# The front of a Trainium2 MLP kernel run once for each half of the tokens

### What is the reference?

```
x = u + mixer(layernorm(u))
    mixer(z) = butterfly(z @ W_b_rank @ W_b_state) @ W_c_rank @ W_c_model + D_vec * z
out = x + down(silu(gate(layernorm(x))) * up(layernorm(x)))
    u: 8192 x 2048 f32;  gate, up: 8192 x 2048;  down: 2048 x 8192
    weights: (int in 0..255 - 128) * scale of the row
```

### What does the change do?

The tokens of a core go through the front in two halves of 512. The input is laid out half by half and loaded so, with the first weight tiles between the halves. Passes, copies, statistics, spreads and scaling take a half as an argument; the PSUM is divided into eight halves of a bank pair. Once the first half's scales are there, a loop over 16 chunks runs `ymm`, gate and, five chunks later, up for the first half; the second half's casts, squares, passes and statistics stand inside this loop. A second loop does `ymm`, gate and up for the second half. Filler matmuls (`idle_work`) go from 3, 4, 6 and 8 in four places to 2 and 4. The butterfly over 256 state columns on 64 partitions becomes one over 128 columns on 128 partitions. The sums that the main loop's first unit needs (`x_sum`, `w_s1` to `w_s4`) stand in and behind the second loop on VectorE.

```diff
-    u_in = nc.dram_tensor("u_in", [D, T], F32, kind="ExternalInput")
+    u_in = nc.dram_tensor("u_in", [128, 2 * KC * H], F32, kind="ExternalInput")
...
     bank = [ctx.enter_context(nc.psum_tensor(f"bank{i}", [128, T], F32)) for i in range(4)]
-    PA, PQ, PX, PS = bank
-    Y = (PX, PS)
+    PX = bank[1]
+    B8 = [bank[i // 2][:, (i % 2) * H:(i % 2 + 1) * H] for i in range(8)]
+    PAh, PQh = (B8[0], B8[5]), (B8[1], B8[7])
+    PG, PT, PE = (B8[6], B8[5]), (B8[0], B8[5]), (B8[4], B8[7])
+    R1, R2, RA = (B8[6], B8[5]), (B8[1], B8[7]), (B8[4], B8[5])
+    Y = (B8[1], B8[3])
+    GB = (B8[0], B8[5], B8[2], B8[7])
+    UB = (B8[4], B8[4], B8[6], B8[6])
...
-            for q in range(NX):
-                k0, k1 = x_chunk(q)
-                y.dma_start(x_v[:, k0:k1, :], u_v[:, k0:k1, :]).then_inc(x_in[q], 16)
-            for u in range(NR):
-                y.dma_start(raw_sb[u][:, :], w_d[u, :, :]).then_inc(raw_in[u], 16)
+            for hh in range(2):
+                for q in range(NX):
+                    k0, k1 = x_chunk(q)
+                    y.dma_start(x_v[:, hh, k0:k1, :], u_v[:, hh, k0:k1, :]).then_inc(x_in[NX * hh + q], 16)
+                if hh == 0:
+                    for u in range(NR):
+                        y.dma_start(raw_sb[u][:, :], w_d[u, :, :]).then_inc(raw_in[u], 16)
             for c in range(KC):
-                y.wait_ge(x_of(c), 16)
-                y.dma_start(out_v[:, c, :], xk(c)).then_inc(x1_st, 16)
-            y.dma_start(xs[:, :], u_v[:, 0, :]).then_inc(xs_in, 16)
+                y.wait_ge(x_of(0, c), 16)
+                y.wait_ge(x_of(1, c), 16)
+                y.dma_start(halves(out_v[:, c, :]), x_v[:, :, c, :]).then_inc(x1_st, 16)
+            y.dma_start(halves(xs[:, :]), u_v[:, :, 0, :]).then_inc(xs_in, 16)
...
+            q0, qo = wqf[:, 0:128], wqf[:, 128:256]
+            qs = (q0, q1_sb[:, :])
+
+            g.wait_ge(af_in, 16)
+            g.tensor_mul(q1_sb[:, :], q0, wqf[:, 288:289].to_broadcast([128, 128])).then_inc(bfly, 1)
+            g.tensor_mul(q2_sb[:, :], qo, wqf[:, 289:290].to_broadcast([128, 128])).then_inc(bfly, 1)
+            g.wait_ge(bfly, 2)
+            g.tensor_add(q1_sb[:, :], q1_sb[:, :], q2_sb[:, :]).then_inc(bfly, 1)
+
+
+            def butterfly(lvl):
+                a, b = 1 << (lvl - 1), 128 >> lvl
+
...
+                src, dst, tmp = v4(qs[lvl % 2]), v4(qs[(lvl + 1) % 2]), v4(q2_sb[:, :])
+                g.wait_ge(bfly, 3 * lvl)
+                g.tensor_mul(dst, src[:, :, 0:1, :].to_broadcast([128, a, 2, b]), fac(0)).then_inc(bfly, 1)
+                g.tensor_mul(tmp, src[:, :, 1:2, :].to_broadcast([128, a, 2, b]), fac(1)).then_inc(bfly, 1)
+                g.wait_ge(bfly, 3 * lvl + 2)
+                g.tensor_add(dst, dst, tmp).then_inc(bfly, 1)
+
+            for lvl in range(1, 8):
+                butterfly(lvl)
...
+            def pass_ac(hh, k):
+                i = KC * hh + k
+                t.wait_ge(x_cast, i + 1)
+                t.wait_ge(x_sq, i + 1)
+                for c in range(0, 96, 32):
+                    t.matmul(PAh[hh][c:c + 32, :], wa[:, k * 128 + c:k * 128 + c + 32],
+                             xlnk(k, hh), start=(k == 0), stop=(k == KC - 1))
+                t.matmul(PAh[hh][96:99, :], wc[:, k * 3:k * 3 + 3],
+                         xsq[:, (i % 8) * H:(i % 8 + 1) * H],
+                         start=(k == 0), stop=(k == KC - 1)).then_inc(ac_mm, 1)
+
+            def pass_b(hh, k):
+                t.matmul(PQh[hh], wb[:, k * 128:(k + 1) * 128], xlnk(k, hh),
+                         start=(k == 0), stop=(k == KC - 1))
+
...
+            def ymm(hh, k):
+                i = KC * hh + k
+                t.wait_ge(xu_done, i + 1)
...
+                if i >= 2:
+                    t.wait_ge(xln_done, i - 1)
+                lo, hi = half(hh)
+                t.matmul(Y[i % 2], t3c[0:97, k * 128:(k + 1) * 128], t3x[0:97, lo:hi],
+                         start=True, stop=False)
+                t.matmul(Y[i % 2], identh[:, :], xu[:, slot(k, 3, hh)],
+                         start=False, stop=True).then_inc(y_mm, 1)
+
+            def std(hh, k, u):
+                for i in (hh, hh + 2):
+                    b = (A11, A12, S3, A22)[2 * (i // 2) + k // NP]
+                    mm = t.matmul((GB, UB)[u][i], wk(u - 2, b, k % NP), xhk(k, hh),
                                   start=(k == 0), stop=(k == KC - 1))
-                mm.then_inc(b_mm, 1)
+                    if k == KC - 1:
+                        mm.then_inc((std_gate, std_up)[u], 1)
+                return mm
+
+            def gate(hh, k):
+                t.wait_ge(xln_done, KC * hh + k + 1)
...
+                std(hh, k, 0)
+
+            def up(hh, k):
...
+                if hh == 1 and k == 0:
+                    t.wait_ge(h_done, 2)
+                mm = std(hh, k, 1)
+                if hh == 1 and k == NP - 1:
+                    mm.then_inc(std_half, 1)
 
...
                 if k >= BK:
                     for kb in range(2 * (k - BK), 2 * (k - BK) + 2) if k < 8 else [k]:
-                        pass_b(kb)
+                        pass_b(0, kb)
...
+            rank(0)
+            turn_rows(0)
+            gram_g(0)
+            idle_work(B8[7], 2)
+            e_sums(0)
+            idle_work(B8[7], 4)
+            spread_r1(0)
+            for k in range(2):
+                pass_ac(1, k)
+                pass_b(1, k)
+            spread_r2(0)
+            spread_t3x(0)
+            for k in range(2, 5):
+                pass_ac(1, k)
+                pass_b(1, k)
+
+            late_passes = {1: (5, 6), 2: (7, 8), 3: (9, 10), 4: (11, 12), 5: (13, 14), 6: (15,)}
+            for k in range(KC + LAG):
+                if k < KC:
+                    ymm(0, k)
+                for kb in late_passes.get(k, ()):
+                    pass_ac(1, kb)
+                    pass_b(1, kb)
+                if 1 <= k <= KC:
+                    gate(0, k - 1)
+                if k >= LAG:
+                    up(0, k - LAG)
+                if k == 8:
+                    rank(1)
+                if k == 10:
+                    turn_rows(1)
+                    gram_g(1)
...
+                if k == 14:
+                    spread_r1(1)
+                if k == 17:
+                    spread_r2(1)
+                    spread_t3x(1)
+            for k in range(KC + LAG):
                 if k < KC:
-                    ymm(k)
-                if k >= 1:
-                    t.wait_ge(xln_done, k)
-                    if k == 1:
-                        t.wait_ge(conv0[0], 2)
-                        t.wait_ge(r2_cp, 2)
-                    if k == NP + 1:
-                        t.wait_ge(conv0[0], 4)
-                    std(k - 1, 0)
-            t.wait_ge(conv0[1], 4)
-            for k in range(KC):
-                mm = std(k, 1)
-                if k == NP - 1:
-                    mm.then_inc(std_half, 1)
+                    ymm(1, k)
+                if 1 <= k <= KC:
+                    gate(1, k - 1)
+                if k >= LAG:
+                    up(1, k - LAG)
...
+            p1_copy(0)
+            t3c_copy(0)
+            g2_copy(0)
+            t3c_copy(1)
+            rstd(0, 0)
+            square(1, 0)
+            r1_copy(0)
+            square(1, 1)
+            rstd(1, 0)
+            square(1, 2)
+            r2_copy(0)
+            t3x_copy(0)
+            square(1, 3)
+            square(1, 4)
             convert0(0, 0)
             convert0(0, 3)
...
+            early_cv = {2: (1, 0), 3: (1, 3), 5: (0, 1), 6: (0, 2), 8: (1, 1), 9: (1, 2)}
+            late_squares = {0: (5, 6), 1: (7, 8), 2: (9, 10), 3: (11, 12), 4: (13, 14), 5: (15,)}
+            for k in range(KC):
+                y_copy(0, k)
+                for kb in late_squares.get(k, ()):
+                    square(1, kb)
+                if k in early_cv:
+                    convert0(*early_cv[k])
+                if k == 6:
+                    p1_copy(1)
+                if k == 8:
+                    g2_copy(1)
+                if k == 12:
+                    rstd(0, 1)
+                if k == 14:
+                    r1_copy(1)
+            rstd(1, 1)
+            r2_copy(1)
+            t3x_copy(1)
+            for k in range(KC):
+                y_copy(1, k)
+                if k == 0:
+                    std_silus(0)
+                if k == 1:
+                    std_silus(2)
+                if k == 3:
+                    convert(0, 0)
+                if k == 5:
+                    convert(0, 2)
+                if k == 6:
+                    s.copy(zx[0:64, :], g2_sb[0:64, :]).then_inc(zx_cp, 1)
+                if k == 10:
+                    s.activation(zx[64:65, :], rows[0:1, :], AF.Identity, scale=-1.0).then_inc(zx_cp, 1)
+            std_silus(1)
+            std_silus(3)
...
+            row_copy(0)
+            e_product(0)
+            stats_rows(0)
+            stats_e(0)
+            cast(1, 0)
```

(271 more changed lines are left out.)

442 lines of the change are left out of this document (145 added, 297 removed).

### What did one profiled run look like?

How to read it: one execution, slowest core, us unless ns; L and a number is a source line. 1 busy time by engine, 2 the same in 40 slices (tenths; PEclk the granted TensorE clock), 3 DMA queues, 4 the chain that set the end, 5 groups by cost and what they waited for, 6 DMA issues and landing times.

```text
span 1235.7 us, 19064 instructions; the slowest of 8 cores (1233.7 to 1235.7 us)
## 1 busy us (share of the span) xinstructions
PE 1211.6 (98%) x6149; PEld 589.1 (48%) x6149; DVE 720.8 (58%) x1237; ACT 788.7 (64%) x910; POOL 97.0 (8%) x116
## 2 busy tenths in 40 slices
PE   4999999999999999999999999999999999999998
PEld 1344545544444555454444545544444554554443
DVE  7677777773236767765234665675233566667323
ACT  4696566666766666666767566566666656666672
POOL 8100000001110000000110000000111000000111
PEclk9899999999999999999999999999999999999999
DMA  8922333326775333333767111112767111111685
GB/s 282 337 70 66 98 86 83 105 53 119 131 145 104 88 95 89 85 86 85 126 130 139 50 53 34 52 37 55 145 118 142 34 53 40 47 52 35 120 150 106
DMA packets 33807, 121.25 MB, mean 98 GB/s; under 512 B 3968, under 2 KB 4176, under 8 KB 33712
## 3 DMA queue, kind: packets, MB, share of 16 engines
q0 software_dynamic: 11472, 41.24, 22.0%
q1 hardware_dynamic: 21792, 78.65, 19.9%
q10 hardware_dynamic: 448, 0.15, 0.1%
HBM read 69.97 MB, written 50.33 MB: 97 GB/s over the span
## 4 chain that ended last, share of the span: by engine, by line
PE 97%; DVE 1%; issue 1%; ACT 1%; DMA 1%; SPq 0%; DVEq 0%; ACTq 0%
PE bank L834 13%; PE bank L843 13%; PE bank L783 13%; PE bank L756 13%; PE bank L797 13%; PE bank L808 13%; PE bank L728 8%; PE bank L855 4%; PE bank L704 2%; PE bank L596 1%; PE bank L827 1%; DMA wcm_f<-wcmt_d 1%; PE bank L611 1%; PE bank L694 0%; PE bank L696 0%
## 5 line engine op out<-in xcount | busy, mean ns | idle before, releaser
L955 ACT ACTIVATE w<-raw,n 128x2048 f16<-128x2048 uint8 x188 | 377.4, 2008 | 0.0
L1369 DVE TENSOR_TENSOR ts<-bank,ts 128x512 f32<-128x512 f32 x62 | 42.9, 692 | 213.5 <-PE bank L834 213.4
L980 ACT COPY bank<-bank 128x512 f32<-128x512 f32 x94 | 53.8, 572 | 111.7 <-PE bank L756 111.4
L834 PE MATMUL bank<-xh,w 128*128 128x512 f16 x496 | 117.2, 379 | 0.0
L783 PE MATMUL bank<-xt,w 128*128 128x512 f16 x496 | 117.2, 379 | 0.0
L797 PE MATMUL bank<-xt,w 128*128 128x512 f16 x496 | 117.2, 379 | 0.0
L843 PE MATMUL bank<-xh,w 128*128 128x512 f16 x496 | 117.2, 379 | 0.0
L756 PE MATMUL bank<-xh,w 128*128 128x512 f16 x496 | 117.2, 379 | 0.0
L808 PE MATMUL bank<-xh,w 128*128 128x512 f16 x496 | 117.2, 379 | 0.0
L1255 DVE SCALAR_TENSOR_TENSOR hb<-bank,us_sb,sg_sb 128x512 bf16<-128x512 f32 x35 | 26.0, 750 | 144.9 <-PE bank L808 144.4
L1002 ACT COPY bank<-bank 128x512 f32<-128x512 f32 x94 | 53.8, 572 | 51.1 <-PE bank L797 51.1
(11 more groups left out here) (206 smaller groups left out, 1874.8 us busy)
## 6 DMA issues: line engine op xcount, KB each, us to landing
raw<-w_d SPq DMA_DIRECT2D x96, 512.0 KB, 3.5
out_d<-ts POOLq DMA_DIRECT2D x62, 512.0 KB, 7.6
out_d<-x_sb SPq DMA_DIRECT2D x16, 512.0 KB, 17.6
xs<-u_in SPq DMA_DIRECT2D x16, 512.0 KB, 4.5
out_d<-xs POOLq DMA_DIRECT2D x16, 512.0 KB, 5.5
x_sb<-u_in SPq DMA_DIRECT2D x6, 1024.0 KB, 18.7
x_sb<-u_in SPq DMA_DIRECT2D x4, 512.0 KB, 21.9
sg_sb<-out_d SPq DMA_DIRECT2D x2, 512.0 KB, 7.2
```

Source lines behind the costliest of these rows:

```text
L834: mm = t.matmul(BD, wk(n, S3, k), mv(T3, k), start=False, stop=(k == NP - 1), skip_group_check=True)
L955: s.activation(w_sb[(n + 2) % NW][:, b * WB:(b + 2) * WB], raw_sb[(n + 2) % NR][:, b * WB:(b + 2) * WB], AF.Identity, bias=n128[:, :]).the ...
L980: s.copy(BB, BA).then_inc(bb_seed, 1)
```

### How fast was the old version?

| | us |
|---|---|
| median of three runs | 1238.53 |
| lowest | 1238.03 |
| profiled execution, its own time | 1237.32 |
| its span, slowest core (others from 1233.7) | 1235.7 |
| TensorE matmuls busy (PE) | 1211.6 (98%) |
| ScalarE busy (ACT) | 788.7 (64%) |
| VectorE busy (DVE) | 720.8 (58%) |
| GpSimd busy (POOL) | 97.0 (8%) |

### What did the forecast say?

TensorE was taken to bound the kernel, busy 1211.6 of 1235.7 us. Main loop start 45 + 28 + 21 + 5 = 99 against 101.63; with narrower casts, 4 us off 1238.5: 1234.5 us, range 1228 to 1241.

### What happened to the run time?

Slower: a run takes 1.5% more time than it did.

The changed kernel takes 1256.55 us (median of four runs, 1255.57 to 1257.58) against 1238.28 us before (median of four, one of which took 1369.88): a ratio of 1.0151, 95% interval 1.0138 to 1.0163. It is 18.3 us slower; 1234.5 us had been forecast, in a range of 1228 to 1241. By the mean span of cores 0 to 3 it is 1252.7 us (four runs). The kernel before has 1234.0 us in its profiled execution, and 1234.2 and 1233.9 us in the two sets of runs in which the experiments were measured. The experiments are compared by that measure, since cores 4 to 7 had a lower clock in many of their runs, whatever the kernel; one run in which cores 0 to 3 had it is left out.

What follows compares the result with a forecast made beforehand.

Steps and rivals of the forecast that it cites:

- the shift of the loop's start: Main loop: TensorE never leaves the chain from 101.63 us on, so the change gains only by an earlier start, forecast 99.
- 2.6 us of waits: Kernel before, 58.00 to 86.79 us: some 120 matmuls need 26.2 us, the rest waits for ScalarE's copies and converts.
- the end of the first half's sums, 31 us forecast: Front of the changed kernel: the first half's sums should end near 31 us.
- the 14 us from there to the first gate matmul: From the first half's sums to the first gate matmul near 45 us: half-size chain, with squares, casts and two converts queued.
- some 4 us of the second half's sums: In the 14 us before the first gate matmul: the second half's sums fill some 4 us of TensorE's time.
- TensorE's work is the same, only cut into halves: Before the main loop: TensorE's work keeps its columns, 128 gate and up matmuls at 0.22 us; only waiting can go.
- 54 us for the two loops: First gate matmul at 45 us to main loop at 99: 28 for half one, 21 for half two, 5 added.
- 49 us of TensorE's work: In the two loops: about 28 us for the rest of half one and 21 us for half two.
- three of mutual waiting in the first loop: Rest of half one: 3 us added because ScalarE and VectorE have 25 to 28 us of work each there.
- two at the seam and behind: 2 us added for the seam between halves and the sums of whole inputs after the last copy.
- part of 2 us: Sums of whole inputs, now after the last copy: priced together with the seam at 2 us.
- The rival named in the prediction: Three engines coupled through PSUM halves and slots wait 0.5 us over 32 steps: 1246 us; no chance of its own given.

### Why was the prediction wrong?

**The main cause.** The change put the work of VectorE and ScalarE between TensorE's matmuls and left those two engines behind it, so that TensorE waits for them in more places than before. It is 18.5 us slower by the mean span of cores 0 to 3 (1252.7 against 1234.2), and up to the main loop's third unit TensorE is idle for 13.4 us more. The largest part that a run shows is VectorE's queue behind the last copy of the second half: with 4.7 us of work taken out of it the kernel took 1246.8 us, 5.9 less, and the 3.7 us that TensorE waits in the main loop's second unit became 0.4. The second is not of the halves at all: the D vector's 8 KB load was issued behind the state weights, and with it first again the kernel took 1248.7 us, 4.0 less. Those two edits, the passes of neighbouring chunks taken together and a second half without its own r2 (the scale of the second layer norm) gave 1242.0 us in one kernel, 10.7 less; the rest of the loss is read from the traces alone.

**Right only from the third unit on: what bounds the kernel.** It was said that the main loop is TensorE's, that the change leaves it alone and that its worth is the shift of the loop's start. From the third unit on nothing changed, and 12.2 of the loss stand at the first unit's start (111.9 against 99.7 us, medians of eight cores). The other 6 us were lost inside the loop's first two units. What there was to gain was also put a little high: from 58.00 to 86.79 us of the kernel before the forecast had 2.6 us of waits, where TensorE is idle for 1.95 us.

**Wrong: the end of the first half's sums, 31 us forecast, 35.5 measured.** The step that failed is the start: the change also issues the load of the state weights ahead of the D vector's, and that was not priced. VectorE's first product on the D vector ran at 9.00 us on core 1; with that load first it ran at 4.91, and the sums then ended at 31.5 us. The forecast gave no working for its 31 us, so that this fits it may be luck.

**Wrong: the 14 us from there to the first gate matmul.** They were 18.1 (35.5 to 53.5). The queued squares, casts and converts had been seen, and some 4 us of the second half's sums were to fill gaps. But TensorE takes its work in program order, and these passes stood in it ahead of the first chunk's matmuls, and two of them needed casts that VectorE took only after it had scaled that chunk. On the eight cores the first `ymm` matmul started 1.8 to 2.6 us after its chunk was scaled, and the first gate matmul 1.9 to 2.7 us after its chunk was copied; before the change it was 0.4 us each. That is about as much as the step was over; no run moved these passes, so it is read from the timelines and not tested. On core 1 the passes themselves waited 2.2 us for squares and 1.2 us for casts, which stood behind the first half's statistics and scaling in the queues of ScalarE and VectorE. On that core the granted clock was 0.50, the lower level (1.2 GHz), from 40 to 52 us, after TensorE had waited for ScalarE and VectorE between short matmuls from 36.6 us on; there a pass of each kind takes 1.09 us together instead of 0.65. The kernel before had such a stretch too (0.71 and 0.50 from 44 to 52 us), so only part of this is new. Taking the passes of neighbouring chunks together, in the same places, ended the sums 1.1 us earlier and the first gate matmul started no earlier.

**Wrong: that TensorE's work is the same, only cut into halves.** A half-size pass is not half the cost: 0.65 us for a half chunk, where two halves in a row took 1.08. That is 0.11 us for each half chunk, at most 3.5 us for 32. Putting the passes of neighbouring chunks together brought two half chunks back to 1.08 us, but the kernel became only 0.8 us faster, within the spread of its runs. Copies are dearer in halves as well: 2 x 586 ns against 1009.

**Wrong in size: 54 us for the two loops.** They took 58.4 (53.5 to 111.9). The forecast had 49 us of TensorE's work, three of mutual waiting in the first loop and two at the seam and behind. On core 1 the stretch is 57.4 us, 51.5 busy and 5.8 idle: the work is 2.5 us over the forecast, the waits 0.8. The waits also stand elsewhere, none up to 75 us, 1.0 us to 80 and 4.8 behind it; 3.4 us of them are for VectorE's scaled chunks and 2.0 for ScalarE's copies. Leaving out the second half's r2 statistics gained only 1.3 us; in that kernel's timeline ScalarE's table load (1.28 us) and a silu stand between two copies, and a gate matmul waits 1.45 us for the second. The Trainium skill, page "ScalarE: Activation LUTs", section "What ACT_TABLE_LOAD costs", gives 1283 ns for the load, as the trace does, and about 1380 ns more for a drain; in this trace a copy ends at 84.48 us and the silu starts at 85.79, so the load alone is seen, and the measurement decides.

**Missed: the first two units of the main loop.** The sums of whole inputs behind the last copy had been priced at part of 2 us. With 4.7 us of work taken out there the kernel gained 5.9 us. They are the head of a queue of some 19 us on VectorE (110.24 to 129.05 on core 1). From 110.24 on TensorE has 15.2 us of matmuls up to where the second unit needs a result near the end of that queue; it stands for the other 3.9 us. Behind the wait the granted clock was at the lower level (0.50 from 130 to 134 us), and the matmuls there cost about 3 us more. Before, the last gate and the up matmuls of the first unit stood as one block of 14.84 us after the copies, and VectorE did these sums under it.

**The rival named in the prediction,** that coupled engines wait for each other at each step, 0.5 us over 32 steps, and end at 1246 us, is seen in the two loops at a third of its price: 16 us were named, and TensorE's idle time there was 5.8 us on core 1. What took the kernel past 1246 us lay elsewhere, in the D vector's load, the gap ahead of the first gate matmul and the main loop's second unit.

**Still open.** With all four edits 8 us remain to the kernel before. The traces show where TensorE stands in them (table load and silus between the loops; passes, squares and casts in the first gap; the lower clock there), but no run took these apart. Why TensorE was busy for 51.5 us in the two loops and not 49 is open too; the changes between kinds of matmuls make about 1 us of it (9 half chunks at 0.11).

### What carries over to other kernels?

Before work of another engine is moved under matmuls, add up that engine's queue from the last thing it waits for to the next thing that TensorE needs from it, not its busy share over the whole run: VectorE was busy 58% of the time and still the limit for some 19 us. What is put into a gap also stands in program order ahead of what the gap waits for. A block of matmuls that looks like a plain tail may be the cover of the next stage's preparation; look at what runs under it before cutting it up. Price the order of small loads too: 8 KB issued one place later cost 4 us.

### What did the runs show of the hardware?

A change between matmuls in 32-column groups and full-width ones costs TensorE 0.1 us each time (a group takes 0.32 us behind a full-width matmul and 0.22 behind a group; a full-width one takes 0.33 behind a group, and two in a row 0.54). An 8 KB load issued right behind one of 145 KB landed about 4 us later (used at 9.00 instead of 4.91 us). One wait of 3.70 us in a long run of matmuls was followed by a stretch at the lower clock (0.50, 1.2 GHz) in which eight matmuls took 3.41 instead of 1.73 us.
